# A graph layer's expert bias as one stacked product, and its attention normaliser from a block matrix

**Profiler page.** The page is one execution under the profiler, slowest core; times in us unless marked ns, Lnnn a source line. Parts: engine busy times, 40 slices in busy tenths (PEclk is TensorE's granted clock), DMA queues, the critical chain, the costliest instruction groups (busy, mean ns, idle before and its releaser), DMA issues.

```text
span 1333.7 us, 27164 instructions
## 1 busy us (share of the span) xinstructions
PE 1179.7 (88%) x8447; PEld 1025.8 (77%) x8447; DVE 939.2 (70%) x3249; ACT 707.3 (53%) x1462; POOL 886.0 (66%) x955
## 2 busy tenths in 40 slices
PE   0089985999999899999999999998999989999997
PEld 0077774888888788788888888887888878888887
DVE  7366664678767767776787678776877776787664
ACT  2965562564555356544644554554556544645654
POOL 3867773567777777777777777777777777775000
PEclk9999996899999999989999999998999989999999
DMA  8575642344444444444444444444344444443000
GB/s 256 175 256 167 206 146 64 91 126 121 131 130 136 119 123 137 129 121 129 137 126 122 128 133 121 130 128 131 116 130 138 129 121 130 136 128 102 16 12 12
DMA packets 110000, 169.69 MB, mean 127 GB/s; under 512 B 31465, under 2 KB 81367, under 8 KB 109910
## 3 DMA queue, kind: packets, MB, share of 16 engines
q0 software_dynamic: 42400, 115.71, 29.8%
q10 hardware_dynamic: 32208, 30.35, 7.2%
q1 hardware_dynamic: 35302, 22.70, 5.7%
HBM read 149.49 MB, written 19.20 MB: 126 GB/s over the span
## 4 chain that ended last, share of the span: by engine, by line
POOL 39%; PE 29%; issue 17%; DVE 8%; ACT 5%; DMA 1%; POOLq 0%; ACTq 0%; SPq 0%; DVEq 0%
POOL ring L646 39%; PE bank L959 8%; PE bank L972 7%; PE bank L893 5%; PE bank L926 4%; ACT lx L728 2%; DVE onehot L1281 1%; PE bank L936 1%; PE bank L985 1%; DVE lstat L1243 1%; ACT ring L723 1%; DVE area L1393 1%; DMA ring<-table_scratch,idx_stage 1%; PE bank L1019 1%; PE bank L1084 1%
## 5 line engine op out<-in xcount | busy, mean ns | idle before, releaser
L646 POOL DMA_INDIRECT ring<-table_scratch,idx_stage x882 | 846.5, 960 | 310.3 <-issue 265.5
L972 PE MATMUL bank<-we,wkv 128*128 128x256 f32 (+1 forms) x2352 | 336.5, 293 | 14.0 <-DVE wkv L1352 12.2
L972 PEld LDWEIGHTS bank<-we,wkv 128*128 128x128 f32 (+1 forms) x2352 | 303.4, 193 | 32.4 <-issue 17.3
L959 PE MATMUL bank<-tokT,we 128*128 128x256 f32 (+1 forms) x2400 | 318.5, 284 | 0.0
L959 PEld LDWEIGHTS bank<-tokT,we 128*128 128x128 f32 x2400 | 297.2, 190 | 0.0
L893 PE MATMUL bank<-ring,onehot 128*128 128x512 f16 x882 | 222.8, 392 | 23.8 <-DMA ring<-table_scratch,idx_stage 23.8
L1352 DVE TENSOR_TENSOR wkv<-bank,wkv 128x512 fp32r<-128x512 f32 (+1 forms) x200 | 135.3, 676 | 129.5 <-ACT wkv L792 128.7
L786 ACT ACTIVATE bank<-bank,be 128x256 f32<-128x256 f32 (+1 forms) x400 | 160.3, 439 | 75.4 <-PE bank L959 70.1
L1393 DVE SCALAR_TENSOR_TENSOR area<-bank,comb,area 128x256 f32<-128x256 f32 (+1 forms) x392 | 169.0, 472 | 14.6 <-PE bank L972 12.3
L1281 DVE TENSOR_SCALAR onehot<-iota_h,dst_rel 128x128 f16<-128x128 f16 x882 | 158.4, 278 | 3.6
L893 PEld LDWEIGHTS bank<-ring,onehot 128*128 128x128 f16 x882 | 77.2, 100 | 107.6 <-issue 22.1
(11 more groups left out here) (149 smaller groups left out, 1520.8 us busy)
## 6 DMA issues: line engine op xcount, KB each, us to landing
ring<-table_scratch,idx_stage POOLq DMA_INDIRECT x882
area<-xn_scratch ACTq DMA_DIRECT2D x48, 256.0 KB
table_scratch<-ring SPq DMA_DIRECT2D x12, 512.0 KB, 2.8
xn_scratch<-lx SPq DMA_DIRECT2D x6, 1024.0 KB, 6.5
area<-in_x ACTq DMA_DIRECT2D x24, 256.0 KB
out<-area ACTq DMA_DIRECT2D x24, 256.0 KB
lx<-in_x SPq DMA_DIRECT2D x5, 1024.0 KB, 13.1
stage_w<-in_we ACTq DMA_DIRECT2D x16, 256.0 KB, 3.3
```

What stands on the lines that cost most here:

```text
L646: pool.indirect_dma_start(out=ring[:, u, j, :].bitcast(F32), out_offset=None, in_=table_d.bitcast(F32), in_offset=bass.IndirectOffsetOnAxi ...
L959: last = pe.matmul(tokens(halves(bank_), s)[:, half], weight[:, wp, k, half * P:(half + 1) * P], tokens(act_parts[:, ap], s)[:, k], start= ...
L972: last = pe.matmul(halves(bank_)[0:r, t, :], act_parts[:, ap, k, t * P:t * P + r], weight[:, wp, k, :], start=n == 0, stop=n == len(pairs) ...
```

**Timings so far.**

| | before |
|---|---|
| median of three runs | 1334.61 us |
| the profiled execution | 1335.39 us, span 1333.7 us |
| TensorE (PE) busy | 1179.7 us, 88% |
| VectorE (DVE) busy | 939.2 us, 70% |
| ScalarE (ACT) busy | 707.3 us, 53% |
| GpSimd (POOL) busy | 886.0 us, 66%; last gather issued at 1225.0 us |
| chain that ended last | POOL 39%, PE 29%, issue 17%, DVE 8%, ACT 5% |
| bias product, one step (timeline, 1239.94) | four matmul records, 1.13 us |
| normaliser product, one step (1243.95) | eight records, 0.95 us |

**Computes.**

```python
# linear attention, q and k after elu(x)+1
qkv = jnp.einsum('blhd,bhde->blhe', q, kv)
normalizer = jnp.einsum('blhd,bhd->blh', q, k_sum) + 1e-06
out = qkv / normalizer[..., None]          # then @ wo + bo
...
# experts: combine is N x 8 with two entries per row
for e in range(E):
    h = gelu(tokens @ w1[e] + b1[e])
    y = h @ w2[e] + b2[e]
    out = out + combine[:, e:e+1] * y
```

**Modification.** The biases are stacked three times in a 72-row F32R matrix (rows 0 to 7 high part, 32 to 39 low part, 64 to 71 high part again; zeros between). The combine weights are written three times in 96 columns and transposed as 72; ScalarE rounds them, and VectorE replaces the third group by their low part. One F32R product then has high x high, high x low and low x high. The normaliser uses a 128 x 128 block matrix of key sums as the stationary side, so that each head's value comes out repeated over its 32 rows in q's own layout; ScalarE adds the epsilon, VectorE takes the reciprocal of the whole tile and multiplies. Spread and transposes go.

```diff
-        ORDER = [... "gin1", "l2 0", "norm", "relu", "recip", "l1 2", "add 0",
-                 "gelu 2", "hot 1 1", "l1 3", "gelu 3", "l2 1", "spread", "l1 4", "add 1", "norm2", "qsplit",
+        ORDER = [... "gin1", "l2 0", "norm", "relu", "norm2", "l1 2", "add 0",
+                 "gelu 2", "hot 1 1", "l1 3", "gelu 3", "l2 1", "l1 4", "add 1", "qsplit",
...
 # ScalarE
-                elif key == "spread":
-                    c_nr.wait(act, s, 1)
-                    act.activation(ex[...], rn8[...].broadcast_to([r, nt * D // HD, HD]), ACT.Copy)
+                elif key == "norm2":
+                    c_n.wait(act, s, 1)
+                    act.activation(tokens(ex, s), tokens(halves(ps_g[1]), s), ACT.Identity, bias=norm_eps[:, 0:1])
...
 # TensorE
                 elif key == "bias2":
                     c_ctc.wait(pe, s, 1)
+                    c_ctl.wait(pe, s, 1)
...
-                    for t in range(tiles_of(s)):
-                        for k in range(KH):
-                            c = (t * KH + k) * (P // HD)
-                            last = pe.matmul(ps_g[1][0:r, c:c + P // HD], qf[:, k, t * P:t * P + r], ksm[:, k, :], ...)
+                    for k in range(KH):
+                        last = pe.matmul(tokens(halves(ps_g[1]), s)[:, k], ksm[:, k, :], tokens(qf, s)[:, k], ...)
-                elif key == "norm2":
-                    c_nx.wait(pe, s, 1)
-                    transposes(ps_g[1], ex, s).then_inc(c_nt.sem, 1)
...
 # VectorE
+                elif key == "combcopy":
+                    c_ctc.wait(dve, s, 1)
+                    low = combT[2 * BG:BR, 0:n]
+                    dve.tensor_tensor(low, ps_l2[1][2 * BG:BR, 0:n], low.bitcast(F32), ALU.subtract)
...
-                elif key == "recip":
-                    dve.tensor_scalar(n8[...], ps_g[1][...], NORM_EPS, None, ALU.add)
-                    dve.reciprocal(rn8[0:r, 0:nt], n8[0:r, 0:nt])
                 elif key == "qsplit":
-                    c_nt.wait(dve, s, 1)
-                    dve.tensor_tensor(tokens(halves(ps_g[1]), s), tokens(halves(ps_g[1]), s), tokens(qf, s), ALU.mult)
+                    c_ne.wait(dve, s, 1)
+                    dve.reciprocal(tokens(ex, s), tokens(ex, s)).then_inc(c_nr.sem, 1)
+                    c_nr.wait(dve, s, 1)
+                    dve.tensor_tensor(tokens(halves(ps_g[1]), s), tokens(qf, s), tokens(ex, s), ALU.mult)
                     c_qhi.wait(dve, s, 1)
                     lo_part(qTs, halves(ps_g[1]), s).then_inc(c_qlo.sem, 1)
...
-                    dve.tensor_tensor(comb[0:r, v, 0:nt, :], pick0[...], pick1[...], ALU.add)
+                    for group in range(3):
+                        last = dve.tensor_tensor(comb[0:r, v, 0:nt, group * BG:group * BG + NE], pick0[...], pick1[...], ALU.add)
```

More of the change, by code:

```diff
@@ L55 @@
 TABLE_SCALE = 2048.0
+BG = 32
+BR = 2 * BG + NE
 LN_EPS = 1e-5
@@ L143, in gps_layer @@
         be1 = sb("be1", [P, NE, KH])
-        be2 = sb("be2", [NE, D])
+        be2 = sb("be2", [BR, D], F32R)
         eps1 = sb("eps1", [P, 1])
@@ L180, in gps_layer @@
         kf = two(1024).rearrange("p (u c) -> p u c", u=2)
+        be2_f = two(3072, D)[0:BR, :]
         kvm = two(3584, KH * P).rearrange("p (k c) -> p k c", k=KH)
@@ L206, in gps_layer @@
         row_i = sb("row_i", [P, 2], I32)
-        ksm = sb("ksm", [P, KH, P // HD])
+        ksm = sb("ksm", [P, KH, P])
+        norm_eps = sb("norm_eps", [P, 1])
         ksum = sb("ksum", [P, KH])
@@ L238, in gps_layer @@
         wr_f = sb("wr_f", [P, KH, NE])
[L239 to L242, removed]
+        comb = sb("comb", [P, 2, SUPER, 3 * BG])
+        combT = sb("combT", [BR, 2 * P], F32R)
         bank = [ctx.enter_context(nc.psum_tensor(f"bank{i}", [P, 512], F32)) for i in range(8)]
@@ L251, in gps_layer @@
         s_whi, s_wlo, s_wlo2 = sem("weight_hi"), sem("weight_lo"), sem("weight_lo_late")
-        s_const, s_bprep = sem("constants"), sem("biases_prepared")
+        s_zero, s_const, s_bprep = sem("bias2_cleared"), sem("constants"), sem("biases_prepared")
         s_dst, s_ctlchain, s_viol = sem("dst_loaded"), sem("control_chain"), sem("violations_summed")
@@ L293, in gps_layer @@
         c_w1, c_r, c_rhi, c_rlo = count("gin1_product", 1), count("gin1_relu", 1), count("gin1_hi", 1), count("gin1_lo", 1)
-        c_nx, c_nt = count("reciprocals_spread", 1), count("reciprocals_transposed", 1)
-        c_n, c_ne, c_nr, c_qs = count("norm_product", 1), count("norm_eps", 1), count("norm_reciprocal", 1), count("q_normed", 1)
+        c_n, c_ne, c_nr, c_qs = count("norm_product", 1), count("norm_plus_eps", 1), count("norm_reciprocal", 1), count("q_normed", 1)
         c_qhi, c_qlo = count("q_hi", 1), count("q_lo", 1)
@@ L301, in gps_layer @@
         c_out = count("out_stored", 16)
-        c_ct, c_ctc, c_b2, c_accb = count("combT_in_psum", 1), count("combT_copied", 1), count("bias2_product", 1), count("acc_with_bias", 1)
+        c_ct, c_ctc, c_ctl = count("combT_in_psum", 1), count("combT_hi", 1), count("combT_lo", 1)
+        c_b2, c_accb = count("bias2_product", 1), count("acc_with_bias", 1)
         c_l1, c_g, c_ghi, c_glo = count("expert_l1", NE), count("gelu", NE), count("gelu_hi", NE), count("gelu_lo", NE)
@@ L348, in gps_layer @@
         STAGE = {"a": ("loadxa", "hot", "agg", "h"), "p": ("loadxn",),
-                 "g": ("trans", "split", "q", "qexp", "gin1", "relu", "norm", "recip", "spread", "norm2", "qsplit",
+                 "g": ("trans", "split", "q", "qexp", "gin1", "relu", "norm", "norm2", "qsplit",
                        "out", "ln2", "tok", "tokT", "toksplit", "router", "weigh"),
@@ L593, in _ @@
             pool.memset(lx[:, TILES - 1, :], 0.0).then_inc(s_lzero, 1)
+            pool.memset(be2_f, 0.0).then_inc(s_zero, 1)
+            pool.memset(comb[:, :, :, :], 0.0).then_inc(s_zero, 1)
             for u in range(2):
@@ L689, in _ @@
             act.dma_start(be1[:, :, :], w["be1"]).then_inc(s_bias, 16)
-            act.dma_start(be2[:, :], w["be2"]).then_inc(s_bias, 16)
             act.dma_start(eps1[:, :], w["eps"].broadcast_to([P, 1])).then_inc(s_bias, 16)
             act.dma_start(wr_f[:, :, :], w["wr"]).then_inc(s_bias, 16)
+            act.wait_ge(s_zero, 1)
+            for group in range(3):
+                act.dma_start(be2_f[group * BG:group * BG + NE, :], w["be2"]).then_inc(s_bias, 16)
             def weight_hi(n):
@@ L734, in _ @@
                 table_hi(stop - 1)
-            act.wait_ge(s_bias, 160)
+            act.wait_ge(s_bias, 192)
             act.activation(wr[:, 0], wr_f[:, :, :], ACT.Copy).then_inc(s_wrs, 1)
+            act.activation(be2[:, :], be2_f, ACT.Copy).then_inc(s_wrs, 1)
             def split_mix(j, u):
@@ L799, in stage @@
                     n = SUPER * P if tiles_of(s) == SUPER else LAST_ROWS
-                    act.activation(combT[:, 0:n], ps_l2[1][0:NE, 0:n], ACT.Copy).then_inc(c_ctc.sem, 1)
+                    act.activation(combT[:, 0:n], ps_l2[1][0:BR, 0:n], ACT.Copy).then_inc(c_ctc.sem, 1)
                 elif key == "split":
@@ L816, in stage @@
                     c_q.wait(act, s, 1)
-                    c_nt.wait(act, s, 0)
+                    c_qs.wait(act, s, 0)
                     for half in range(KH):
@@ L833, in stage @@
                     act.activation(tokens(rTs[:, 0], s), tokens(halves(ps_g[0]), s), ACT.Copy).then_inc(c_rhi.sem, 1)
-                elif key == "spread":
-                    c_nr.wait(act, s, 1)
[L837 to L840, removed]
+                elif key == "norm2":
+                    c_n.wait(act, s, 1)
+                    act.activation(tokens(ex, s), tokens(halves(ps_g[1]), s), ACT.Identity, bias=norm_eps[:, 0:1]).then_inc(c_ne.sem, 1)
                 elif key == "qsplit":
@@ L1012, in stage @@
                     for t in range(tiles_of(s)):
-                        last = pe.transpose(ps_l2[1][0:NE, t * P:t * P + r], comb[0:r, v, t, :], ident[0:r, 0:r])
+                        last = pe.transpose(ps_l2[1][0:BR, t * P:t * P + r], comb[0:r, v, t, 0:BR], ident[0:r, 0:r])
                     last.then_inc(c_ct.sem, 1)
@@ L1046, in stage @@
                     c_hlo.wait(pe, s, 1)
-                    r = rows(s)
-                    for t in range(tiles_of(s)):
-                        for k in range(KH):
-                            c = (t * KH + k) * (P // HD)
-                            last = pe.matmul(ps_g[1][0:r, c:c + P // HD], qf[:, k, t * P:t * P + r], ksm[:, k, :],
-                                             start=True, stop=True, skip_group_check=True)
+                    for k in range(KH):
+                        last = pe.matmul(tokens(halves(ps_g[1]), s)[:, k], ksm[:, k, :], tokens(qf, s)[:, k], start=True, stop=True,
+                                         skip_group_check=True)
                     last.then_inc(c_n.sem, 1)
-                elif key == "norm2":
-                    c_nx.wait(pe, s, 1)
-                    transposes(ps_g[1], ex, s).then_inc(c_nt.sem, 1)
```

(37 more changed lines are left out.)

**Estimate beforehand.** GpSimd's gathers (about 45 us per step) and TensorE were taken as nearly level bounds. 43.5 - 1.4 + 3 = 45.1 us per step gave near 1342 us; clock falls added 36 us; forecast 1372 us, range 1338 to 1418.

**Outcome.** New time over old: 1.0695, so slower.

The changed kernel took 1431.11 us (median of 4 runs, 1428.76 to 1434.21) against 1335.46 us for the kernel before: a ratio of 1.0695, 95% interval 1.0656 to 1.0735, some 96 us slower. The forecast of 1372 us (1338 to 1418) had the direction and fell short in size.

A forecast was written before the change was run, and what follows sets the result against it.

The forecast's parts named there:

- The pace: Main loop: GpSimd's gathers take about 45 us per step, TensorE about 43.5 us, leaving it 1 to 2 us.
- The saving: TensorE's work per step: cheaper bias product and no transposes (0.66 us) were to free some 1.4 us.
- The reciprocal's price: VectorE, ahead of scaling q: 6.2 ns per value, so an estimated 3.3 us for 512 values per partition.
- The stall: TensorE's output product waits for the low part of q: 2.5 to 3.5 us per step.
- the sum of a step without the clock: Main loop: 43.5 - 1.4 + 3 = 45.1 us per step, level with GpSimd; end near 1342 us.
- the starting 43.5 us: TensorE's own step before the change, estimated from steps without a gather wait (43.2 and 44.3 us).
- The term for the clock: TensorE slows behind a wait, about 4.5 us lost, in some 40% of steps: 1.8 us over 20 steps, 36 us.
- The addition: Whole kernel: near 1342 us without clock falls, plus 36 us for falls, was given as 1372 us.
- The far end: Whole kernel: with a clock fall in each step, the end was put near 1420 us.
- The way to end faster: VectorE runs ahead of TensorE, hiding the wait; last two steps keep 1.4 us each: 1329 us; chance of faster 0.09.

**Why the prediction had the direction right and the size wrong.**

**What made the kernel slower.** One instruction of VectorE. The change takes the reciprocal of the normaliser over a whole 128 x 512 tile, 3.34 us, where the kernel before took it over 16 values per partition, 0.25 us. With that reciprocal replaced by a copy of the same tile (0.42 us), and everything else of the change in place, the kernel took 1336.73 us against 1337.42 us for the kernel before: no loss is left. The reciprocal stands between the normaliser and the scaling of q, and TensorE's output product, next in its fixed order, waited 3.8 us on average for q in each step (95.4 us in all, 4.2 us before). Behind that wait the granted clock fell to 0.50.

**The sum, from runs.** Against the run with the copy the excess is 94.4 us. The instruction is 2.93 us longer in 24 steps: 70 us. Keeping TensorE busy with overwritten products during the wait gave back 43 us, which is the clock. 70 and 43 are 113, 19 us more than measured. That these 19 us were hidden is an estimate; it fits that the run with the copy still waits 17.2 us for gathered rows and the changed kernel not at all.

**Step by step.**

- The pace. It was said that GpSimd's gathers and TensorE run almost level in the loop, so that TensorE's saved time by itself gains little. The outcome was so: with the bias change alone TensorE's busy time fell by 18 us and the kernel took 1337.77 us, as before. That the gathers are the reason is not shown by it, for a new wait for the low part of the combine weights took 13.9 of the 18 us. The saving was said to be 1.4 us per step; busy time fell by 29.9 us with the copy in place of the reciprocal (1179.7 to 1149.8), 1.2 us per step.
- The reciprocal's price, 3.3 us worked out from its cost for 2 and for 16 values: right, 3.34 us. The Trainium skill ("VectorE: DVE Perf Modes", First, the fixed hardware budget) says that the reciprocal is an iterative divide with a repeat count of 8. The rows agree in direction: 256 more values cost 1.60 us (1744 to 3342 ns), 6.2 ns each, against 1.3 ns per value for a subtraction over the same tile (0.69 us for 512).
- The stall, 2.5 to 3.5 us per step and 3 in the sum: mis-sized a little. Most steps show 3.5 to 3.8 us.
- **The step that failed is the sum of a step without the clock**: 43.5 us less 1.4 saved plus 3 of stall, 45.1 us, was said to be level with GpSimd, so that the stall by itself cost almost nothing and the kernel would end near 1342 us if the clock never fell. With the wait filled by overwritten products, and so no fall behind it, the kernel took 1387.77 us, 46 us more than that. A step took 46.5 us (1116.2 us from the first to the last scaling of q, 24 steps), 1.4 us more than the 45.1, which is 34 of the 46 us; the kernel before took 44.57 us per step. The terms that were too small or left out: the stall (3.8 us and not 3), the saving (1.2 and not 1.4), the wait for the low part of the transposed combine weights (15.2 us in the changed kernel, 0.6 per step, not priced), and the longer waits for low parts of the experts (22.1 us, before 12.2 us, 0.4 per step, not priced). These make 2.0 us and not 1.4, so the starting 43.5 us was probably somewhat high as well; that was not tried.
- The term for the clock, a fall in some 40% of the steps at 4.5 us each, 1.8 us on average: the average was right by luck, for both of its factors were wrong. In the changed kernel the clock fell in every full step, with 24 output matmuls in 4.3 to 5.5 us against 3.0 us at full clock. A fall cost 1.8 us and not 4.5 (43 us over 24 steps, from the filled wait). The price was carried over from one wait for gathered rows behind which the slow stretch lasted about 10 us. Counted over 20 steps the term made 36 us and not 43.
- The addition. 36 us on top of the 1342 us said for no falls make 1378 us, and the forecast was 1372. So the 59 us that it fell short are 46 from the step without the clock, 7 from the count of steps, and 6 from the addition. The far end of about 1420 us for a fall in every step came near the measured 1431 us only because a price too high stood on a base too low, and the range, up to 1418 us, left it out.
- The way to end faster, VectorE running ahead so that the stall hides, did not happen: nothing in its order lets it start q earlier. Moved earlier in that order, the same reciprocal cost 20 us instead of 96 (1358.88 us against 1338.49 us), with a wait of 2.0 us per step on average in front of an expert product; the clock fell behind that wait in 6 of 24 steps.

**What to carry to other kernels.**

Fewer instructions and fewer matmuls are not fewer microseconds: price each instruction that the new layout widens by its cost per element, and put a costly one like the reciprocal (6.2 ns per value here) on the narrow form, before the spread. In a statically ordered pipeline ask what the widened instruction stands in front of; its whole length can fall on the next engine once the slack, here an estimated 19 us in all, is used up; at an earlier place the same instruction cost 20 us instead of 96. And a TensorE wait is charged twice where the clock falls behind it: shortening a wait of 3.8 us, or filling it with work whose result is overwritten (43 us here), can be worth more than the work costs.

**What the runs showed of the hardware.**

- The clock's answer to a wait is not a plain function of its length. Behind waits of 3.5 to 3.8 us for q it fell in the changed kernel (0.50 in the stretch after it, 1.2 GHz); with the normaliser's change alone it held behind the same 3.75 us in 3 of the 23 full steps behind the first (1.00 from 986.0 to 1003.0 us in one of them). With half the tile inverted the waits were 1.9 to 2.2 us in nearly all steps, and it fell in 10 of 23. In the kernel before, it fell behind 2.31 us for gathered rows (0.52 from 727.2 us) and held behind 3.10 us (1.00 from 360.9 to 370.0 us). With the reciprocal moved earlier it held behind 1.56 us and fell behind 2.73 us (0.50 from 767.3 to 770.5 us). The Trainium skill ("TensorE: Matmul & The Clock Gate", What's actually happening) names two states, 1.2 and 2.4 GHz, and says that activity releases the slower one; the levels of 0.50 and 1.00 in the stretches agree.
- The slow stretch had no fixed length either: about 10 us behind a wait for gathered rows in the kernel before (0.52 and 0.50 from 727.2 to 737.3 us), 5.3 us in the step of the changed kernel at 759.9 us, and less in most of its steps (0.62 on average over the 4.5 us from 662.9 us, then 1.00). What decides that was not tried.
- Overwritten matmuls in a wait made a kernel faster: 600 more TensorE matmul records, 43 us less.
